# Feed-forward image by image instead of in pairs, query-key projection two steps ahead, row maxima 12 places ahead

## The edit

The feed-forward's second half takes one image in each step, not a pair in each odd step: `z` and the products are half as wide, so there are 48 products with weights of 128x128 for one image where there were 48 for two. Queries and keys are projected for image j+2, late in step j, and split there; the transfer into the stacks waits until the scores that last read them are done. The maxima start 12 places ahead, not 8. Weights of the next layer's projections are loaded earlier, and one more opening step is run. The core of the diff:

```diff
-IDFT_OPS = 30
+IDFT_OPS = 26
-SPLIT_LAG = 2
-UNIT_LEAD = 8
+UNIT_LEAD = 12
-SPLIT_AT, INVERT_AT = 23, 25
-QK_AT = [(0, 0), (1, 1)]
-PROJ_AT = [(2, 2), (3, 0)]
-ROWS_AT, INV_AT = [(6, 1), (14, 1)], [(6, 3), (14, 3)]
-V_AT = [[(12, 2), (12, 2)], [(12, 2), (13, 2)]]
-V_T_AT = [[(13, 0), (13, 2)], [(15, 0), (15, 2)]]
-FC1_AT = [[(7, 1), (7, 2), (9, 0), (9, 2), (11, 3), (12, 0)],
-          [(7, 0), (7, 1), (10, 0), (10, 3), (11, 0), (11, 2)]]
-GELU_AT = [(12, 1), (12, 1)]
-FC2_AT = [[(3, 1), (3, 2), (3, 3)],
-          [(4, 0), (4, 3), (5, 0), (5, 1), (5, 3), (6, 0)],
-          [(7, 3), (8, 0), (8, 3), (9, 0), (9, 2), (9, 3)],
-          [(12, 2), (12, 2), (12, 2), (12, 3), (12, 3), (12, 3)]]
+SPLIT_AT, INVERT_AT = 19, 21
+QK_AT, QK_REST_AT = [59, 61], [60, 63]
+PROJ_AT = [6, 8]
+ROWS_AT, INV_AT = [22, 54], [24, 55]
+V_AT, V_T_AT = [50, 52], [56, 57]
+FC1_AT = [18, 20, 38, 40, 42, 44]
+GELU_AT = 47
+FC2_AT = [[11, 12, 13, 14, 15, 16],
+          [26, 27, 28, 30, 31, 32, 34, 35]]
...
-    z = sb(st, "z", [P, HT, Z_SLOTS, 2, WIN])
+    z = sb(st, "z", [P, HT, Z_SLOTS, WIN])
...
-        step(-1, -1, 1, False, False, True, False)
-        step(0, 0, 0, True, False, True, False)
-        step(1, 0, 1, True, True, True, False)
+        step(-2, 0, False, False, False, True, False)
+        step(-1, 1, False, False, True, True, False)
+        step(0, 0, True, False, True, True, False)
+        step(1, 1, True, True, True, True, False)
...
                 sp.dma_start(parts_d[u].rearrange("s p n -> p s n"), parts[:]).then_inc(parts_out, 16)
+                if not isinstance(k, int) or k > 1:
+                    sp.wait_ge(s_full, 64 * (k - 1))
                 sp.wait_ge(parts_out, 16 * k + 16)
...
-                pool.wait_ge(used["fc2"], 4 * q)
-                pool.wait_ge(dft_step, DFT_IMG * (2 * q + 1))
-                n, taken = 2 * WIN, [0]
+                pool.wait_ge(used["fc2"], 2 * img + 2)
+                pool.wait_ge(dft_step, DFT_IMG * (img + 2))
+                n, taken = WIN, [0]
...
                 for b in range(4):
-                    for s in range(2):
-                        image = state[:, bass.ds((2 * q - 2 + s) % N_IMG, 1), :].rearrange(
-                            "p o (h y n b) -> p (o y) h n b", h=8, y=4, b=4)[:, :, :, :, b]
-                        add_to = outs[b].rearrange("p y (s h n) -> p s y h n", s=2, n=8)[:, s]
-                        op(image, image, add_to, add)
+                    image = image_at(img, slice(0, POS)).rearrange("p (h y n b) -> p y h n b", h=8, y=4, b=4)[..., b]
+                    op(image, image, outs[b].rearrange("p y (h n) -> p y h n", n=8), add)
...
-                        if (post if s else ffn) and (c, h) == GELU_AT[s]:
-                            gelu(q, s)
+                        if post and HEADS * c + h == GELU_AT:
+                            gelu(j - 1)
...
-                k, at = j + 1, slice(HALF * n, HALF * n + HALF)
+                k, at = j + 2, slice(HALF * n, HALF * n + HALF)
...
-                        before = divmod(HEADS * c + h - SPLIT_LAG, HEADS)
-                        if prep and before in QK_AT:
-                            split(j, QK_AT.index(before), True)
+                        if early and HEADS * c + h in QK_REST_AT:
+                            split(j, QK_REST_AT.index(HEADS * c + h), True)
...
-                    pe.wait_ge(qkv_w_in, 32 * (k // N_IMG) + 32)
-                    last = nc.tensor.matmul(bank[:], w_qk[:], image(k), start=True, stop=True)
+                    pe.wait_ge(qk_w_in, 16 * ((k + 1) // N_IMG) + 16)
+                    last = nc.tensor.matmul(bank[:], w_qk[:], image_at(k + 1, at), start=True, stop=True)
...
-                    cols = 2 * WIN
-                    if n == 0:
-                        products = [(cols * w, w, w, 1, t, t == 0, t == HT - 1)
-                                    for w in range(4) for t in range(HT)]
-                    else:
-                        products = [(2 * cols * (e % 2), *part, 2, t, (t, x) == (0, 0), (t, x) == (HT - 1, 1))
-                                    for e in (2 * n - 2, 2 * n - 1) for t in range(HT)
-                                    for x, part in enumerate(((4 + e, 4 + 3 * e), (A_COEF + e, 5 + 3 * e)))]
+                    products = [(WIN * w, w, w, 1, t, t == 0, t == HT - 1)
+                                for w in range(4) for t in range(HT)] if n == 0 else []
+                    products += [(WIN * (4 + 2 * e) - HALF * n, *part, 2, t, (t, x) == (0, 0), (t, x) == (HT - 1, 1))
+                                 for e in ((0, 1), (2, 3, 4, 5))[n] for t in range(HT)
+                                 for x, part in enumerate(((4 + e, 4 + 3 * e), (A_COEF + e, 5 + 3 * e)))]
```

More of the change, by code:

```diff
@@ L700, with bank_jobs @@
 DONE_AT = 1
-SPLIT_AT, INVERT_AT = 23, 25
-QK_AT = [(0, 0), (1, 1)]
-PROJ_AT = [(2, 2), (3, 0)]
-ROWS_AT, INV_AT = [(6, 1), (14, 1)], [(6, 3), (14, 3)]
-V_AT = [[(12, 2), (12, 2)], [(12, 2), (13, 2)]]
-V_T_AT = [[(13, 0), (13, 2)], [(15, 0), (15, 2)]]
-FC1_AT = [[(7, 1), (7, 2), (9, 0), (9, 2), (11, 3), (12, 0)],
-          [(7, 0), (7, 1), (10, 0), (10, 3), (11, 0), (11, 2)]]
-GELU_AT = [(12, 1), (12, 1)]
-FC2_AT = [[(3, 1), (3, 2), (3, 3)],
[3 rows of a table removed]
-def bank_jobs(s, attn, post, prep, ffn):
-    jobs = {(c, h): [] for c in range(CHUNKS) for h in range(HEADS)}
+SPLIT_AT, INVERT_AT = 19, 21
[7 more added lines that the diff above has]
+          [26, 27, 28, 30, 31, 32, 34, 35]]
+def bank_jobs(attn, post, prep, early, ffn):
+    jobs = [[] for _ in range(CHUNKS * HEADS)]
     def add(kind, n, at, piece=0):
@@ L728, in bank_jobs @@
     for n in range(2):
+        if early:
+            add("qk", n, QK_AT[n])
         if prep:
-            add("qk", n, QK_AT[n])
-            add("v", n, V_AT[s][n])
-            add("vt", n, V_T_AT[s][n])
+            add("v", n, V_AT[n])
+            add("vt", n, V_T_AT[n])
         if post:
@@ L738, in bank_jobs @@
             add("inv", n, INV_AT[n])
-    if post if s else ffn:
-        for n, at in enumerate(FC1_AT[s]):
+        if ffn:
+            for piece, at in enumerate(FC2_AT[n]):
+                add("fc2", n, at, piece)
+    if post:
+        for n, at in enumerate(FC1_AT):
             add("fc1", n, at)
[L742 to L745, removed]
     return jobs
@@ L803, in layers @@
     ones_ready = sem(st, "ones_ready")
-    qkv_w_in = sem(st, "qkv_w_in")
+    qk_w_in = sem(st, "qk_w_in")
+    v_w_in = sem(st, "v_w_in")
     pe_w_in = sem(st, "pe_w_in")
@@ L810, in layers @@
     used = {k: sem(st, f"{k}_used") for k in ("qk", "v", "vt", "rows", "inv", "proj", "fc1", "fc2")}
-    per = {"qk": 2, "v": 2, "vt": 2, "rows": 2, "inv": 2, "proj": 2, "fc1": 2 * HT, "fc2": 4}
+    per = {"qk": 2, "v": 2, "vt": 2, "rows": 2, "inv": 2, "proj": 2, "fc1": 2 * HT, "fc2": 2}
     split_step = sem(st, "split_step")
@@ L843, in layers, with count, image_at @@
     pe_col = lambda dy, dx: 3 * (dy + 1) + dx + 1
[L845 to L854, removed]
+    ahead_by = {"qk": 2, "v": 1, "vt": 1, "proj": -1, "fc1": -1, "fc2": -2}
+    def count(kind, n, j):
         if kind in ("rows", "inv"):
             return 2 * j + 1 + n
-        return per[kind] * (j - 1 if kind == "proj" else j + 1) + n
+        return per[kind] * (j + ahead_by[kind]) + n
+    def image_at(i, at):
+        return state[:, i % N_IMG, at] if isinstance(i, int) else \
+            state[:, bass.ds(i % N_IMG, 1), at].rearrange("p o n -> p (o n)")
     def run(eng, step, leave=None):
-        step(-1, -1, 1, False, False, True, False)
-        step(0, 0, 0, True, False, True, False)
-        step(1, 0, 1, True, True, True, False)
+        step(-2, 0, False, False, False, True, False)
+        step(-1, 1, False, False, True, True, False)
+        step(0, 0, True, False, True, True, False)
+        step(1, 1, True, True, True, True, False)
         with eng.Fori(1, PAIRS - 1) as q:
[L868 to L874, removed]
+            step(2 * q, 0, True, True, True, True, True)
+            step(2 * q + 1, 1, True, True, True, True, True)
+        step(IMAGES - 2, 0, True, True, True, False, True)
+        step(IMAGES - 1, 1, True, True, False, False, True)
+        step(IMAGES, 0, False, True, False, False, True)
         if leave:
             leave(0, 0)
-        step(2 * PAIRS, PAIRS, 0, False, False, False, True)
-        if leave:
             with eng.Fori(1, LEAVE_EARLY) as r:
                 leave(r, 1)
-        step(2 * PAIRS + 1, PAIRS, 1, False, False, False, True)
+        step(IMAGES + 1, 1, False, False, False, False, True)
         if leave:
@@ L924, in spread, with qk_weights, v_weights @@
                                  inv_d[hf, HALF * h:HALF * h + HALF].partition_broadcast(HD)).then_inc(norm_in[hf], 16)
+            def qk_weights(layer):
+                wait_from(sp, full["qk"], 2 * N_IMG * layer)
+                sp.dma_start(w_qk[:], io["qk_t"][layer]).then_inc(qk_w_in, 16)
+            def v_weights(layer):
```

(71 more changed lines are left out.)

45 lines of the change are left out of this document (22 added, 23 removed).

## The computation

```python
for i in range(3):
    bf = bf + attention(bf, qkv_w[i], proj_w[i], pe_w[i])
    bf = bf + fmffn(bf, fc1_w[i], fc1_b[i], cw[i], fc2_w[i], fc2_b[i])

def attention(x, qkv_w, proj_w, pe_w):          # 4 heads, keys of 16, values of 32, n = 1024
    qkv = conv1x1(x, qkv_w).reshape(b, 4, 64, n)
    q, k, v = jnp.split(qkv, [16, 32], axis=2)
    attn = softmax(einsum('bhdn,bhdm->bhnm', q, k) * 16 ** -0.5, axis=-1)
    out = einsum('bhdj,bhij->bhdi', v, attn) + dwconv3x3(v, pe_w)
    return conv1x1(out, proj_w)

def fmffn(x, fc1_w, fc1_b, cw, fc2_w, fc2_b):   # 340 hidden channels, windows of 4x4
    t = gelu(fc1_w @ x + fc1_b)
    f = rfft2(windows(t), norm='ortho') * complex(cw)   # 64 windows an image
    return fc2_w @ irfft2(f, norm='ortho') + fc2_b
```

## The kernel as it stood

| what | before |
|---|---|
| time, median of 3 | 5027.02 us |
| span of the profiled execution | 5026.6 us |
| PE (TensorE) busy | 4178.9 us, 83% |
| DVE (VectorE) busy | 3832.9 us, 76% |
| ACT (ScalarE) busy | 3731.6 us, 74% |
| POOL (GpSimd) busy | 2365.2 us, 47% |
| one turn of the layer loop (two images) | 2535.30 to 2714.96 us, 179.66 us |

### Profiler output for the unedited kernel

The page is one execution under the profiler, slowest core; times in us unless marked ns, Lnnn a source line. Parts: engine busy times, 40 slices in busy tenths (PEclk is TensorE's granted clock), DMA queues, the critical chain, the costliest instruction groups (busy, mean ns, idle before and its releaser), DMA issues.

```text
span 5026.6 us, 70360 instructions
## 1 busy us (share of the span) xinstructions
PE 4178.9 (83%) x17522; PEld 1490.7 (30%) x17522; DVE 3832.9 (76%) x4911; ACT 3731.6 (74%) x6655; POOL 2365.2 (47%) x3621
## 2 busy tenths in 40 slices
PE   4798687888888888888888888888888888888887
PEld 1233222332232233223223323322332332233234
DVE  7894487778878887887877788778887878888732
ACT  1221388888888888888888888888888888888842
POOL 6300005436544743644564374456437436544754
PEclk9898798999999999999999999999998999999988
DMA  5324222212112121221212121121311212121135
GB/s 204 142 108 188 69 47 54 44 24 45 26 35 36 26 45 25 47 52 31 41 26 43 26 42 29 26 46 24 72 26 34 38 26 44 25 43 29 26 138 201
DMA packets 128910, 283.48 MB, mean 56 GB/s; under 512 B 31088, under 2 KB 37744, under 8 KB 121712
## 3 DMA queue, kind: packets, MB, share of 16 engines
q1 hardware_dynamic: 128624, 280.95, 23.3%
HBM read 189.76 MB, written 91.10 MB: 56 GB/s over the span
## 4 chain that ended last, share of the span: by engine, by line
PE 30%; issue 19%; DVE 14%; ACT 9%; POOL 9%; DMA 5%; SPq 2%; DVEq 1%; ACTq 0%; POOLq 0%
PE bank L1440 8%; PE pv_ps L1472 7%; PE max_ps L1487 5%; DVE neg_max L1242 5%; PE s_ps L1458 4%; ACT max_ps L1175 4%; DMA k_st<-parts_scratch 4%; ACT prob L1165 3%; PE bank L1422 3%; POOL z L1070 3%; POOL z L1018 2%; POOL tmp L1018 2%; DMA parts_scratch<-parts 1%; DVE att L1280 1%; POOL hid L1018 1%
## 5 line engine op out<-in xcount | busy, mean ns | idle before, releaser
L1242 DVE TENSOR_REDUCE neg_max<-max_ps 128x1 f32<-128x1024 f32 x1536 | 1865.7, 1218 | 573.5 <-PE max_ps L1487 523.5
L1165 ACT ACTIVATE prob<-s_ps 128x512 f32<-128x512 f32 x3072 | 1756.0, 612 | 598.8 <-PE s_ps L1458 586.4
L1175 ACT ACTIVATE max_ps<-max_ps,neg_max 128x1024 f32<-128x1024 f32 x1536 | 1698.0, 1105 | 81.2 <-DVE neg_max L1242 79.3
L1487 PE MATMUL max_ps<-k_st,q_st 96*128 96x512 bf16 x3072 | 968.4, 398 | 432.1 <-ACT max_ps L1175 318.7
L1458 PE MATMUL s_ps<-q_st,k_st 99*128 99x512 bf16 x3072 | 1185.0, 396 | 79.2 <-ACT prob L1165 58.9
L1472 PE MATMUL pv_ps<-prob,v_t 128*32 128x512 f32 x6144 | 876.3, 644 | 1.0 <-ACT prob L1165 1.0
L1070 POOL TENSOR_TENSOR z<-tmp 128x256 f32<-128x256 f32 x144 | 101.0, 727 | 1483.2 <-DVE tmp L1331 1481.3
L1458 PEld LDWEIGHTS s_ps<-q_st,k_st 99*128 99x128 bf16 x3072 | 303.1, 99 | 1116.7 <-ACT prob L1165 822.0
L1018 POOL TENSOR_TENSOR tmp<-hid 128x512 f32<-128x512 f32 (+1 forms) x288 | 325.5, 1182 | 654.2 <-ACT hid L1152 639.8
L1280 DVE SCALAR_TENSOR_TENSOR att<-v,w_pe,att 128x496 f32<-128x496 f32 (+3 forms) x768 | 589.5, 768 | 0.1
L1440 PE MATMUL bank<-z,w_fc 128*128 128x256 f32 (+3 forms) x2304 | 516.4, 359 | 46.8 <-DVE v L1308 24.8
(11 more groups left out here) (125 smaller groups left out, 3855.2 us busy)
## 6 DMA issues: line engine op xcount, KB each, us to landing
parts_scratch<-parts SPq DMA_DIRECT2D x48, 768.0 KB, 3.6
q_st<-parts_scratch SPq DMA_DIRECT2D x288, 128.0 KB, 6.2
k_st<-parts_scratch SPq DMA_DIRECT2D x288, 128.0 KB, 6.6
xa<-in_x SPq DMA_DIRECT2D x32, 1024.0 KB, 7.7
norm<-inv_scratch SPq DMA_DIRECT2D x384, 64.0 KB, 2.0
x_scratch<-xa SPq DMA_DIRECT2D x16, 1024.0 KB, 4.1
x<-x_scratch SPq DMA_DIRECT2D x12, 1024.0 KB, 5.5
fc_freq_scratch<-fc_f SPq DMA_DIRECT2D x3, 3072.0 KB, 9.8
```

What stands on the lines that cost most here:

```text
L1165: nc.scalar.activation(prob[c % 2][:, h, :], s_ps[i % 2][:], ACT.Exp).then_inc(prob_ready, 1)
L1175: nc.scalar.activation(max_ps[unit % 2][:], max_ps[unit % 2][:], ACT.Exp, bias=neg_max[:, odd, unit:unit + 1], accum_out=row_sum[:, odd, u ...
L1242: nc.vector.tensor_reduce(neg_max[:, odd, unit:unit + 1], max_ps[unit % 2][:], op=ALU.max, axis=AX.X, negate=True).then_inc(max_ready, 1)
L1487: last = nc.tensor.matmul(max_ps[unit % 2][:, keys], q_st[at][0:KQ, h, first:first + P], k_st[at][0:KQ, h, keys], start=True, stop=True)
```

## On the chip

The kernel now needs 1.5% more time.

The changed kernel takes 5110.45 us (median of 4 runs, 5103.58 to 5118.07) against 5030.67 us of the kernel before in the same runs; the ratio is 1.0154 (95% interval 1.0132 to 1.0175).

The account below looks back on a forecast made before the run. It held even steps bound by the query-key, split and transfer chain, fc2 stretches by full TensorE. 66.5 less 1, plus 24, made 89.5 us an image against 89.8, some 15 us saved; with smaller savings 5010 us, between 4925 and 5095.

Parts of the forecast that it names:

- the transfer into the stacks would leave the chain: Even step's query-key chain: the longer lead takes the transfer off it, stacks being asked for 20 places after it can begin.
- an fc2 product does not get cheaper below 128 columns: fc2 on TensorE: 0.52 us a product at 256 columns, 0.35 at 128, and 0.35 taken for 64 too.
- The way to a slower kernel that it named: Whole loop: bunched pieces starve ScalarE and the gelu leaves a hole, 1.5 us more an image, 5090 us; slower 0.38.
- The gelu leaving TensorE an unfilled hole: At the gelu: TensorE is left without work, one of two conditions for 1.5 us more an image, 5090 us.
- Bunched fc2 pieces starving ScalarE: Places 11 to 16, four fc2 products each: they starve ScalarE, one of two conditions for 5090 us.
- the turn of 179.66 us taken as the loop's: Loop before the change: one turn of two steps, 179.7 us, served as base, 89.8 us an image.
- 89.5 us an image: Whole new step: 66.5 us up to the gelu, less 1 for lead and clock, plus 24 behind it, against 89.8.
- behind the gelu the step needs 24 us: End of the step: the even step's 24 us behind the gelu holds for every step, none having fc2 there any more.
- Up to the gelu the step was cheaper than forecast: Step up to the gelu (place 49): 48 products of 16.8 us, again about 66.5 us, less 1 for lead and clock.
- The halves of the turn: Loop before: even step about 82 us, odd step with fc2 98 of 179.7, counted from a query-key projection at 2556.5 us.
- The size of the fc2 term: fc2 on TensorE: a pair goes from 22.9 to 33.6 us, 10.7 more, part hidden in the even step's slack.
- The lead's worth: Longer lead of queries and keys: about 5 us of a pair, with the clock's loss, from taking the transfer off the chain.

## Review

### Why the prediction was wrong

**The main cause: in the changed kernel TensorE has no work while ScalarE is in the gelu, and runs at half clock after it in every step.** ScalarE is blocked for 5.8 us in each image (a table load of 1.28 us, 3.23 us of gelu, a load of 1.28 us back). Before, the value projections and, in every second step, 12 fc2 products of 256 columns stood there; now TensorE waits 5.07 us at every gelu, 218 us of such waits in the loop against 47. With the gelu's block taken away (the gelu left out, a cheap exponential in its place) the changed kernel fell by 167 us and the kernel before by 60. The difference of 107 us is more than the 80 us that the change cost, and the changed kernel was then the faster one, 4943.69 against 4968.96 us. Moving just that work out of the gelu in the kernel before cost 258 us. About 49 of these were waits of other work that the move crowded, and GpSimd's share of the chain rose with it from 9 to 20%, so the hole's own part of the 258 is not known.

**Where the time lies.** Counted by the first exponential of scores at each place, over 42 steps, the first 40 of a step's 64 places took 51.3 us for 53.6 before, 2.3 us less. The last 24, with the gelu, took 39.1 us for 34.9, 4.2 us more. The step as a whole rose by 1.9 us, to 90.4.

**The clock.** In the stretch behind the 5.07 us wait the granted clock was 0.76; the first value projection took 1.92 us, against 1.02 us at full clock. The levels are 2.4 GHz and half of it. The mean over the run fell from 0.944 to 0.921. In the kernel before, the clock was as low behind the gelu of an even step (0.60 over the next 5 us, in the mean of all), but full behind that of an odd step, where fc2 products stood in it; after the change it was 0.51 behind every gelu. The Trainium skill ("TensorE: Matmul & The Clock Gate", section "What's actually happening") has the gate set by how busy TensorE has been recently, and the trace agrees: of the block's 5.85 us TensorE was busy for 4.72 us in odd steps before (clock 1.00 behind it), 3.20 us in even steps before (0.60) and 1.42 us in the changed kernel (0.51).

**What the forecast had right.** That the transfer into the stacks would leave the chain held: 72 us of waits went to none. That an fc2 product does not get cheaper below 128 columns held too (274 ns an instruction at 128 columns, 268 at 64). The way to a slower kernel that it named, 5090 us, had two conditions. The gelu leaving TensorE an unfilled hole is what happened. Bunched fc2 pieces starving ScalarE hardly show: places 8 to 15, where most of them stand, took 11.2 us for 10.8 before.

**The step that failed, the largest term: the turn of 179.66 us taken as the loop's.** The forecast set its 89.5 us an image against 89.83, half of the one turn that was read. That turn is at the slow end; the mean of 21 turns is 176.9 us, 88.46 us an image. That is 1.4 us an image, or 66 us over 48 images. With the forecast's own 89.5 us and the right base the kernel would already have been called slower by about 1 us an image.

**The second failed step: behind the gelu the step needs 24 us, as in an even step.** The forecast took the end of the even step as it was, with two value projections inside the gelu, for a step whose table puts both behind it, along with the query-key projections. From the start of the gelu's table load to the end of the step the kernel before took 23.8 us in even steps and 23.0 in odd ones; the changed step took 28.2 us in the mean, and 28.7 in one case (2560.58 to 2589.30), 2.9 of them the wait at the turn. Its gelu comes two places earlier, which is some 2 us of the difference; the rest, 2 us, is the failure. Up to the gelu the step was cheaper than forecast: 62.1 us to place 47, where some 65.5 were put to place 49. The whole step came out at 90.4 us, not 89.5, another 43 us over 48 images.

**The halves of the turn.** The forecast gave the even step 82 us and the odd one 98. It counted from a query-key projection at 2556.5 us, which is the second one of its step; the first stands at 2548.1. By the first exponential of each step this turn has 88.4 and 91.4 us, and the loop 86.5 and 90.5 in the mean. So the two kinds of step are nearer to each other than it held.

**The size of the fc2 term.** The forecast added 10.7 us of TensorE's time a pair. It took the busy time of each form on its own, and forms overlap. By the whole group fc2 rose from 516.4 to 623.2 us, 107 us, or 4.5 us a pair (107 / 24). Of it little reached the end in the changed kernel: with half as many and twice as wide products (half of the sum left out) it still took 5093.62 us, 17 less. In the kernel before, the same narrowing cost 115 us. Spreading fc2 over both steps may thus be part of the 2.3 us that the first 40 places gained; it was not measured by itself.

**The lead's worth.** About 5 us a pair were put on it. With the longer leads alone in the kernel before it took 5029.07 us, no change: the waits for the transfer were replaced by waits for VectorE's split and read-outs (62 us at the output projection). With queries and keys at the changed kernel's late places it was not run alone.

**What stays open.** Putting the value projections back into the gelu of the changed kernel, two places later than it had been, did not win the time back but cost 27 us more (5137.32 us, clock 0.907). It restored the filling of the old even step, behind which the clock had been low before too, and left out the fc2 products of the odd step. A gelu of the changed kernel filled as the odd step's was not run, so no run shows the loss won back with the gelu in place. Why the low clock lasted longer there than with an empty gelu (0.72 for 0.88 in the second 5 us behind it), no run shows.

### What to carry to other kernels

When a table of places is rewritten, look first at where another engine is blocked for long (a change of function on ScalarE, here 5.8 us) and what the old table had put there: such work can be worth more than its own time, since the clock behind the block hangs on it. Moving it by one to five places cost 258 us, other engines' waits included, while narrowing the products cost 115 us in the kernel before and widening them again saved 17 us in the changed one. Take the base of a sum from many turns of a loop, and the busy time of a group from the group as a whole, not from its forms.

### What the runs showed of the hardware

- **A wait at the turn of a long loop.** With some 200 instructions more in TensorE's loop, a wait stands at the turn, mostly of 2.4 to 3.5 us (5.6 us at two turns of the changed kernel). For most turns the profile names nothing that TensorE waited for. The engine's instruction queue moved 3.51 MB in 214 packets for 0.38 MB in 23. This came with narrow products and with empty instructions alike, and went when the products were wide again. (191 packets more over 22 turns are 8.7 a turn, at 16.4 KB each.) The Trainium skill ("Runtime: NRT & Kernel Launch", section "Instruction fetch mechanics") gives TensorE 2048 instructions of 128 KiB, refilled in blocks of 16 KiB, and warns that a taken branch to a target outside the current two pages must wait for its fetch; packet size and place of the wait agree.
- **Empty instructions are not free on TensorE.** At 96 that each raise a semaphore TensorE stood for 14.6 us, 0.15 us each, where the kernel before had 3 to 4 us of waits (3.85 us for the transfer, 1.05 and 2.23 us at the gelu).
- **The switch of function costs its load and little more.** The load took 1.28 us and the gelu began 1.30 us after the load's start; the load back began 0.01 us after the gelu's end. The Trainium skill ("ScalarE: Activation LUTs", section "What ACT_TABLE_LOAD costs") has 1.283 us for the load, as here, and 1.38 us of draining beside it; here no such gap stands before or behind a load, so the measurement decides.
- **The clock fell behind short idle stretches too.** With the gelu filled but for waits of 1.3 and 2.9 us the granted clock was 0.54 behind it, and 0.54 in the kernel before at waits of 1.05 and 2.23 us; with one wait of 1.12 us it stayed at 1.00.
